# Second layer's step list with norms ahead of splits, and three scalings by ScalarE

## What was changed

1. The list. A new step `qn` at tick -14 finishes `hf` on VectorE; before, that happened at `qt` (tick -12). `rk` moves from tick +33 to +35, `ct` from +35 to +37, and the list grows by one tick.
2. New steps `xs` (tick -22) and `yn` (ticks +15 and +28) are ScalarE's: VectorE only writes the scale columns, and ScalarE applies them to the tiles. Before, VectorE applied them, and `nf` and `ln` had to be through at `xT` (-21) and `yT` (+16, +29).
3. `mt`: the masked copy of the maxima is four ScalarE activations with a column as scale instead of one VectorE multiply.
4. GpSimd's scatters for sequences 6 and 7 stand behind splits 3, 5 and 7 (6, 6 and 28 of them) instead of 5 behind every split. Gathers of sequences 1 and on wait for the last `wo`.
5. The sort of the second half is finished at J = 4 of the second stage instead of J = 0.

```diff
+        at(base - 22, ("xs", b, 0), ("xs", b, 1))
         at(base - 21, ("xT", b, 0), ("xT", b, 1))
...
         at(base - 17, ("hf", b))
+        at(base - 14, ("qn", b))
...
+        at(base + 15, ("yn", b, 0))
         at(base + 16, ("yT", b, 0))
         at(base + 23, ("wo", b, 1))
+        at(base + 28, ("yn", b, 1))
         at(base + 29, ("yT", b, 1))
         at(base + 30, ("nd", b))
-        at(base + 33, ("rk", b))
+        at(base + 35, ("rk", b))
         if b % PER == PER - 1:
-            at(base + 35, ("ct", b // PER))
+            at(base + 37, ("ct", b // PER))
...
                     if b > PER + 1:
-                        n = (b - PER - 2) * 40 + c * 5
-                        for m in range(n, n + 5):
-                            scatter(0, m // TILES, [m % TILES])
-            scatter(0, 2, range(80 - 2 * TILES, TILES))
+                        for _ in range({3: 6, 5: 6, 7: 28}.get(c, 0)):
+                            scatter(0, sent // TILES, [sent % TILES])
+                            sent += 1
+            scatter(0, 2, range(sent - 2 * TILES, TILES))
             for k in range(NT):
                 gather(0, k)
+            full(pool, ("wo", NB - 1, 1))
...
+                if kind == "xs":
+                    act.wait_ge(xscale_ready, b + 1)
+                    for c in range(a * HC, (a + 1) * HC):
+                        ins = act.activation(xn[:, c, :], X[:, b % NX, c, :], ACT.Copy, scale=xscale[:, c:c + 1])
+                    ins.then_inc(xn_ready, 1)
+                elif kind == "mt":
+                    ps = full(act, st)[96:96 + NH, 0:2 * P]
+                    for h in range(NH):
+                        ins = act.activation(QST[96:96 + NH, b % 2, h, 2 * r * P:2 * (r + 1) * P], ps, ACT.Copy, scale=own_head[96:96 + NH, h:h + 1])
+                    freed(st, ins)
+                elif kind == "yn":
+                    act.wait_ge(yscale_ready, b * 2 + f + 1)
+                    for c in range(HC):
+                        y = Y[:, b * NC + f * HC + c, :]
+                        ins = act.activation(y, y, ACT.Identity, scale=yscale[:, f, 0, c:c + 1], bias=yscale[:, f, 1, c:c + 1])
+                    ins.then_inc(y_ready, 1)
...
-                elif kind == "xT":
+                elif kind == "xs":
                     finish("nf", st[1])
...
-                elif kind == "qt" and st[2] == 0:
+                elif kind == "qn":
                     finish("hf", st[1])
...
-                elif kind == "mt":
-                    freed(st, dve.tensor_tensor(QST[96:96 + NH, b % 2, :, 2 * r * P:2 * (r + 1) * P], ps.unsqueeze(1).broadcast_to([NH, NH, 2 * P]),
-                                                own_head[96:96 + NH, :].unsqueeze(2).broadcast_to([NH, NH, 2 * P]), ALU.mult))
...
-                elif kind == "yT":
+                elif kind == "yn":
                     finish("ln", st[1], st[2])
...
-                    if J == 0 and a == 0:
+                    if J == 4 and a == 0:
                         finish("st", HALVES - 1)
```

More of the change, by code:

```diff
@@ L854, in phase_b @@
     attn1 = []
-    for n in range(-26, len(SPAN) + 17):
+    for n in range(-26, len(SPAN) + 18):
         if 0 <= n < len(SPAN):
@@ L890, in phase_b @@
                 order.append(("pv", b, r))
-        elif st[0] not in ("nf", "hf", "pre"):
+        elif st[0] not in ("nf", "hf", "qn", "pre", "xs", "yn"):
             order.append(st)
@@ L927, in phase_b @@
         rs = sb("rs", [P, 4, 48])
+        xscale = sb("xscale", [P, NC])
+        yscale = sb("yscale", [P, 2, 2, HC])
         G0 = sb("G0", [P, NT, NC, D])
@@ L934, in phase_b @@
         hb = lambda name, shape, dt=F32: held.enter_context(nc.sbuf_tensor("b_" + name, shape, dt))
+        QST = hb("QST", [P, 2, NH, T], F32R)
+        KST = hb("KST", [P, 2, KV, T], F32R)
         wqkv = hb("wqkv", [P, 2 * D])
@@ L952, in phase_b @@
         KS = hb("KS", [P, NS, KV, 3, HD])
-        QST = hb("QST", [P, 2, NH, T], F32R)
-        KST = hb("KST", [P, 2, KV, T], F32R)
         V = hb("V", [P, 2, NC, KV * HD])
@@ L982, in phase_b @@
         high_ready = sem("high_ready")
+        xscale_ready, yscale_ready = sem("xscale_ready"), sem("yscale_ready")
         pv_done, y_ready, qn_ready = sem("pv_done"), sem("y_ready"), sem("qn_ready")
@@ L1117, in split @@
                 pool.tensor_tensor(ks[:, :, 1, :], k, KS[:, c % NS, :, 0, :], ALU.subtract).then_inc(split_ready, 1)
+            sent = 0
             for b in range(NB):
@@ L1144, in _ @@
                 kind = st[0]
-                if kind == "xT":
+                if kind == "xs":
+                    _, b, a = st
+                    act.wait_ge(xscale_ready, b + 1)
[3 more added lines that the diff above has]
+                elif kind == "mt":
+                    _, b, r = st
+                    ps = full(act, st)[96:96 + NH, 0:2 * P]
[3 more added lines that the diff above has]
+                elif kind == "yn":
+                    _, b, f = st
+                    act.wait_ge(yscale_ready, b * 2 + f + 1)
[3 more added lines that the diff above has]
+                    ins.then_inc(y_ready, 1)
+                elif kind == "xT":
                     _, b, a = st
@@ L1250, in layernorm, with norm_after @@
                     yield
+            def norm_after(b, f):
+                cs = list(range(f * HC, (f + 1) * HC))
+                yield from stats(Y[:, b * NC:(b + 1) * NC, :], cs)
+                step(dve.tensor_scalar(rs[:, 3, 0:HC], mv[:, cs[0]:cs[-1] + 1, 1], 1e-5, None, ALU.add))
+                yield from rsqrt(HC)
+                if b:
+                    dve.wait_ge(y_ready, b * 2 + f - 1)
+                step(dve.tensor_copy(yscale[:, f, 0, :], rs[:, 0, 0:HC]))
+                yield
+                dve.scalar_tensor_tensor(yscale[:, f, 1, :], mv[:, cs[0]:cs[-1] + 1, 0], -1.0, rs[:, 0, 0:HC], ALU.mult, ALU.mult).then_inc(yscale_ready, 1)
+                yield
             def norm_front(b):
@@ L1262, in norm_front @@
                 yield from rsqrt(NC)
[L1263 to L1269, removed]
+                if b:
+                    dve.wait_ge(xn_ready, b * 2)
+                dve.tensor_copy(xscale[:, :], rs[:, 0, 0:NC]).then_inc(xscale_ready, 1)
+                yield
             def heads_front(b):
@@ L1418, in _ @@
                         dve.tensor_tensor(mine[:, 0, :], mine[:, 0, :], mine[:, 1, :], ALU.max).then_inc(max_ready, 1)
-                elif kind == "mt":
-                    _, b, r = st
-                    ps = full(dve, st)[96:96 + NH, 0:2 * P]
-                    freed(st, dve.tensor_tensor(QST[96:96 + NH, b % 2, :, 2 * r * P:2 * (r + 1) * P], ps.unsqueeze(1).broadcast_to([NH, NH, 2 * P]),
-                                                own_head[96:96 + NH, :].unsqueeze(2).broadcast_to([NH, NH, 2 * P]), ALU.mult))
                 elif kind == "st":
@@ L1444, in _ @@
                     dve.wait_ge(x_used, b * 2 + f + 1)
-                    mine = Y[:, b * NC:(b + 1) * NC, :]
-                    queue.append((("ln", b, f), layernorm(mine, mine, range(f * HC, (f + 1) * HC), y_ready)))
-                elif kind == "yT":
+                    queue.append((("ln", b, f), norm_after(b, f)))
+                elif kind == "yn":
                     finish("ln", st[1], st[2])
```

## The program it belongs to

```python
# third block (L1_attn): 4 query heads, 2 key heads, head size 32
h = rmsnorm(x, norm_w)
q, k, v = h @ Wq, h @ Wk, h @ Wv              # split into heads, k and v repeated
q, k = l2norm(q), l2norm(k)
attn = softmax(where(causal, (q @ k.T) * exp(log_temperature), -inf))
x = layernorm(x + (x + gate * (attn @ v) @ Wo))
# fourth block (L1_ffn): for each of three trees q, k, v
for _ in range(4):                            # depth 4: 15 nodes, 16 leaves
    cur = 2 * cur + 1 + (x . node_w[cur] + node_b[cur] >= 0)
out = relu(x @ w1[leaf] + b1[leaf]) @ w2[leaf] + b2[leaf]
x = layernorm(x + (x + softmax(q @ k.T / sqrt(128)) @ v))
```

## Baseline

| | before |
|---|---|
| time, median of 3 (lowest to highest) | 2806.76 us (2802.35 to 2807.29) |
| the profiled execution's own time | 2805.48 us |
| its span | 2803.6 us |
| TensorE matmul busy | 2501.4 us (89%) |
| VectorE busy | 1894.9 us (68%) |
| ScalarE busy | 1231.9 us (44%) |
| GpSimd busy | 518.4 us (18%) |
| granted TensorE clock, mean | 0.949 |

### Its profile

The page is one execution under the profiler, slowest core; times in us unless marked ns, Lnnn a source line. Parts: engine busy times, 40 slices in busy tenths (PEclk is TensorE's granted clock), DMA queues, the critical chain, the costliest instruction groups (busy, mean ns, idle before and its releaser), DMA issues. The chain is left out here.

```text
span 2803.6 us, 59995 instructions
## 1 busy us (share of the span) xinstructions
PE 2501.4 (89%) x21320; PEld 1976.8 (71%) x21320; DVE 1894.9 (68%) x6295; ACT 1231.9 (44%) x2417; POOL 518.4 (18%) x696
## 2 busy tenths in 40 slices
PE   4999999999999999999993698888777987798998
PEld 3888888888888888888882455545445665577776
DVE  5676676767677776776764687777856636554577
ACT  3444544445434454444541354444334543354443
POOL 2000000000000000000000111111064613777351
PEclk9999999999999999999997698999778999899999
DMA  2000000000000000000000000000022564477421
GB/s 93 2 25 25 25 25 1 25 26 25 26 1 25 25 25 8 19 26 25 9 5 27 10 9 1 9 9 9 9 76 74 165 170 124 122 217 215 131 52 32
DMA packets 168143, 135.35 MB, mean 48 GB/s; under 512 B 18785, under 2 KB 157153, under 8 KB 166369
## 3 DMA queue, kind: packets, MB, share of 16 engines
q1 hardware_dynamic: 151600, 105.40, 13.0%
q0 software_dynamic: 12288, 25.19, 3.0%
q10 hardware_dynamic: 4016, 1.38, 0.2%
HBM read 91.80 MB, written 58.98 MB: 54 GB/s over the span
## 5 line engine op out<-in xcount | busy, mean ns | idle before, releaser
L723 PE MATMUL bank<-V,PT 128*128 128x65 f32 x2048 | 255.9, 278 | 0.0
L1167 ACT ACTIVATE b_PTb<-bank,b_scal 128x512 f32<-128x512 f32 x288 | 186.1, 691 | 139.0 <-PE bank L1588 78.6
L723 PEld LDWEIGHTS bank<-V,PT 128*128 128x128 f32 x2048 | 238.2, 191 | 8.8
L1413 DVE TENSOR_REDUCE b_MX<-bank 128x1 f32<-128x512 f32 (+3 forms) x304 | 194.6, 657 | 64.6 <-PE bank L1564 36.7
L350 ACT ACTIVATE AOT<-bank 128x512 f32<-128x512 f32 x128 | 77.2, 603 | 359.6 <-PE bank L740 359.6
L332 ACT ACTIVATE tmp<-bank 128x512 f32<-128x512 f32 x264 | 166.1, 651 | 141.8 <-PE bank L681 141.8
L1103 POOL DMA_INDIRECT b_G<-sorted_out,b_POS x192 | 184.4, 961 | 226.8 <-DMA sorted_out<-b_OB 150.3
L274 POOL TENSOR_TENSOR hlo<-hT,hhi 128x512 fp32r<-128x512 f32 x17 | 27.2, 1598 | 980.6 <-ACTq L323 980.6
L1093 POOL DMA_INDIRECT sorted_in<-b_Y,b_POS x192 | 187.2, 975 | 56.2 <-issue 56.2
L551 DVE TENSOR_TENSOR PT<-bank,mask 128x512 f32<-128x512 f32 x256 | 164.2, 683 | 12.3 <-PE bank L706 12.3
L1198 ACT ACTIVATE b_Pb<-bank,b_nb 128x512 f32<-128x512 f32 x128 | 86.9, 683 | 177.9 <-DVE b_nb L1481 177.9
(11 more groups left out here) (254 smaller groups left out, 5979.1 us busy)
## 6 DMA issues: line engine op xcount, KB each, us to landing
b_WB<-c_leaves SPq DMA_DIRECT2D x288, 97.0 KB
sorted_in<-c_zero SPq DMA_DIRECT2D x96, 192.0 KB, 3.4
b_XB<-sorted_in SPq DMA_DIRECT2D x72, 256.0 KB, 3.5
sorted_out<-b_OB SPq DMA_DIRECT2D x72, 256.0 KB
xl<-L_attn_x SPq DMA_DIRECT2D x17, 256.0 KB, 2.9
x_mid<-xo SPq DMA_DIRECT2D x17, 256.0 KB, 2.0
b_X<-x_mid SPq DMA_DIRECT2D x8, 512.0 KB, 4.0
out<-b_O SPq DMA_DIRECT2D x16, 256.0 KB, 2.7
```

What stands on the lines that cost most here:

```text
L723: ins = pe.matmul(ps[h][:, j * W:(j + 1) * W], PT[:, (2 * p + h) % 4, j, :], V[:, s % 2, 8 * half + 2 * j + h, :], start=False, stop=True, ...
L1167: freed(st, act.activation(PTb[:, n % NPT, :], full(act, st)[:, :], ACT.Exp, scale=scal[:, 2:3]))
L1413: freed(st, dve.tensor_reduce(mine[:, part, h:h + heads], ps, AX.X, ALU.max))
```

## Timing with the edit

The kernel now needs 3.4% less time.

| | after |
|---|---|
| time, median of 3 (lowest to highest) | 2711.08 us (2707.75 to 2711.24) |
| ratio to before (95% interval) | 0.966 (0.9638 to 0.9682) |
| span of the profiled execution | 2706.0 us |
| TensorE matmul busy | 2466.1 us |
| VectorE busy | 1829.6 us |

What follows compares the result with a forecast made beforehand. Between about 1600 and 2320 us TensorE, walking a fixed list and stopping for late inputs, was taken as the bound. Gains of 25, 15 and 25 us less 5 us made 60 us, so 2747 us, range 2712 to 2784 us.

Steps and rivals of the forecast that it cites:

- heads' norms finished two ticks ahead of the transposes: TensorE's split transposes: five ordinary sequences each lose most of a wait of up to 7.0 us, 5 us each, 25 us.
- rank and count steps two ticks later: TensorE's 19.3 us of waits before the rank matmul for VectorE's routing go almost wholly, gaining 15 us.
- scatters no longer between the splits of sequences 6 and 7: GpSimd in sequences 6 and 7: no group of scatters ahead of each pair of splits, 25 us, part a higher clock.
- three scalings moved from VectorE to ScalarE: ScalarE, its exponentials behind it, stands still at the new steps until VectorE has finished the norms: 5 us lost.
- the two terms of the list: Waits before split transposes and rank matmul: 25 us from the earlier heads' norms and 15 us from the rank wait.
- the feared wait of ScalarE for VectorE's columns: At three points of each sequence: exponentials 4 us late at each would lose 96 us, ending near 2840 us; slower, chance 0.03.
- a part of VectorE's burst would only move and delay the maxima: VectorE in the five ordinary sequences: hence 5 us taken for each, from a wait of up to 7.0 us.
- ScalarE's prices: ScalarE's new work per sequence: sixteen activations of the 283 ns size and sixteen small ones, some 9 to 10 us.

## Looking back

### Why the prediction fell short

The kernel became 96 us faster, and 60 us had been forecast. The direction was right, and what was missing is mainly one part: moving three scalings from VectorE to ScalarE gave 34 us, where the forecast had a loss of 5 us. Term by term, each part's worth being the time that came back when it alone was put back as before (uncertain by some 8 or 9 us):

| part | forecast | measured |
|---|---|---|
| heads' norms finished two ticks ahead of the transposes | 25 us | 20 us |
| rank and count steps two ticks later (and the sort's later end) | 15 us | 11 us |
| scatters no longer between the splits of sequences 6 and 7 | 25 us | 36 us (30 us alone in the old kernel) |
| three scalings moved from VectorE to ScalarE | 5 us lost | 34 us gained |
| sum | 60 us | 96 us whole; the parts put back singly add to 101 us |

The parts add up to the whole within their uncertainty. That leaves no sizeable share for what no run took back: the gathers' wait for the last `wo`, and the new place of two tiles in SBUF.

**The step that failed** is the last term. The prediction worked out that VectorE would lose 9.9 us less about 1 us of its 62.6 us for each sequence, and then gave that no value in the sum: only a loss of 5 us stood there, for ScalarE standing still at the new steps until VectorE had its columns ready. With the three scalings put back on VectorE the kernel took 2741.0 us, 34 us more by the ratios: the term was 39 us off, against 11 us for the scatters and 9 us the other way for the two terms of the list, which are hardly outside the uncertainty. And the feared wait of ScalarE for VectorE's columns was 0.8 us in all: at the new steps VectorE had nearly always been through, and ScalarE, busy 35.5 of 80 us before, had the room. Its work grew by 11.4 us in an ordinary sequence, more than the 9 to 10 us that were forecast; no run prices that by itself, but the 34 us are what was left after it.

**How VectorE's relief reached the kernel.** VectorE is busy 78% of an ordinary stretch of the kernel before (63.2 of 80.4 us), which looks as if a quarter were spare, but its work comes in bursts that end on the path. The chain of waits ran through VectorE from 1914.8 to 1936.6 us, then through GpSimd's first splits to TensorE, which had stood for 7.0 us. Lines of that chain (start, length, what):

```profile
1914.77 1.77 DVE b_share L1433
...
1924.35 0.60 DVE b_Y L1245 x2
1924.95 0.60 DVE b_MX L1413
1925.55 0.52 DVE b_Y L1245 x2
...
1931.32 1.68 DVE b_share L1433
...
1935.16 1.42 DVE b_QN L1282 x3
...
1939.52 1.09 PE bank L1543 x4
```

After the change the same stretch of the chain begins with the first `b_share` and ends with the heads' norms in 18.4 us (1881.8 to 1900.2) instead of 21.8:

```profile
1881.82 1.77 DVE b_share L1466
...
1891.39 0.17 DVE b_yscale L1288
...
1898.24 1.98 DVE b_QN L1320 x4
...
1903.15 1.09 PE bank L1575 x4
```

Two things shortened it: the four scalings of `b_Y` (1.1 us on the chain) became one column operation of 0.17 us on it, and the second `b_share` with its multiply, 2.1 us, now comes behind the norms, because they end at an earlier step. So most of this is the earlier norms' doing, and only about 1 us of the 3.4 is the moved scalings'. With the scalings alone back on VectorE TensorE's wait for the splits was in fact no longer than with the change, 22.0 against 21.7 us, and its wait for the maxima 18.1 against 13.8 us. The lost time lay spread over the sequences: in the eight stretches from the first `wo` of sequence 0 to the second of sequence 7 TensorE was idle 10.4 us and busy 14.0 us longer than with the change. That relieving VectorE and its list gave about 34 us is shown; by which waits, and how much of it is the busy time and how much the stops for TensorE's transposes that the masked copy puts into VectorE's list (42.2 us in 17 stops with that copy alone put back), stays open.

The forecast also took it that a part of VectorE's burst would only move and delay the maxima. TensorE's wait for them did grow, from 10.1 to 13.8 us, but with the norms finished at the old step it was still 13.4 us: their earlier end did not cause it.

**The scatters.** Before, 5 scatters of nearly 1 us, with gaps of 0.3 us, stood behind each split, and between 2028 and 2110 us TensorE stood four times before the transposes, 21.3 us in all and up to 7.0 us at a time. The forecast had no group of scatters ahead of a pair of splits any more; in fact two of the four pairs of a sequence, splits 4 and 5 and splits 6 and 7, still have six scatters ahead of them. Its 25 us, "part of it a higher clock", did not say how large that part was, and 36 us came back (30 us with the scatters alone regrouped in the kernel before). With only the scatters put back, the sixth of the eight stretches, 75.9 us with the change, took 98.5, of which 12 us were TensorE's busy time alone (68.3 to 80.5 us), at a clock of 0.83 instead of 0.98. These stops were paid twice, once as idle time, once in the instructions behind them.

**The clock elsewhere.** The forecast took idle time as the gain and nothing for the clock in ordinary sequences, though the row that it read had 0.91 there. Over all eight sequences TensorE's busy time fell 32 us, a third of the gain, but only 6.6 us of it in the four ordinary ones; 21.5 us lie in the two stretches with the scatters. How it arises is seen around one stop of the kernel before, in four stretches:

```profile
1924.00:1931.10 7.10, 5.50 (x58) 2.46 (x50) 6.84 (x21) 3.79 (x6) 0.00 (x0) 1.00 0.00 0
1931.10:1938.10 7.00, 0.00 (x0) 0.00 (x0) 5.35 (x12) 0.00 (x0) 1.39 (x5) 0.75 0.00 0
1938.10:1945.00 6.90, 6.57 (x47) 4.68 (x47) 0.89 (x1) 3.53 (x6) 6.50 (x20) 0.76 0.00 0
1945.00:1960.00 15.00, 13.07 (x130) 8.67 (x128) 12.85 (x42) 6.05 (x10) 2.72 (x9) 1.00 0.01 2
```

TensorE ran at full clock (1.00), stood for 7.0 us, and the clock fell while it stood and came back only some time after it had started again: means of 0.75 and 0.76 say that it was at the lower of its two levels (1.2 of 2.4 GHz) for about half of each of these stretches, an estimate from those two means. The transposes right behind the stop took 428 ns on average, against a median of 273 ns over the kernel. The section "What's actually happening" of the Trainium skill's page "TensorE: Matmul & The Clock Gate" describes a gate that is throttled by default and that activity opens; the trace agrees, with 0.75 and 0.76 in the two stretches after 1931 us and 1.00 on either side.

**ScalarE's prices.** The forecast had taken 283 ns, the duration of a 128x128 copy without a column; with a column as scale the same size took 392 ns, with columns as scale and bias 489 ns. The section "What ACT_TABLE_LOAD costs" of the Trainium skill's page "ScalarE: Activation LUTs" states that each column operand adds about 93 ns; here the first adds 109 ns (the copy read PSUM, the scalings read SBUF) and the second 97. It made little difference to the time: in the eight stretches none of TensorE's waits is for ScalarE, and the first sequence's transposes, which do wait for its scaled input, stood 31.7 us against 30.7 us for VectorE's before.

### What to carry to other kernels

When a fixed list is walked by several engines, do not price the relief of one at nothing because its mean share of busy time leaves room or because no long wait bears its name: here an engine busy 78% of the time paid back about half of each microsecond taken from it, spread over many short waits. Putting that part back alone gave the price; one stretch of the chain of waits did not. Look for a less busy engine that walks the same list, and hand it the application of the scales while the first keeps the small columns. Keep slow issues such as indirect DMAs out from between the pieces that TensorE waits for, and price a stop of several microseconds at its length plus the slower instructions behind it (12 of the 22.6 us lost in the stretch where the scatters cost most).

### What the runs showed of the hardware

Between two kernels with the same instructions up to there (two tiles lie elsewhere in SBUF), the front of the second layer differed by 7 us, and its granted clock with it. From the first input transpose to the first `wo`, the kernel before:

```profile
1547.40:1628.10 80.70, 61.88 (x360) 41.93 (x360) 50.53 (x128) 30.56 (x61) 18.36 (x56) 0.74 0.00 1
```

and the one with only the scatters regrouped:

```profile
1543.80:1617.10 73.30, 53.39 (x361) 35.98 (x362) 50.17 (x129) 30.22 (x61) 17.60 (x54) 0.88 0.00 1
```

VectorE's work is the same to 0.4 us, and TensorE's is 8.5 us shorter at 0.88 than at 0.74. In the eight profiles this front has three clocks: 0.88 (73.3 us, this kernel and the one with only the masked copy on VectorE), 0.81 (about 75 us, the changed kernel and the three others with the two norms applied by ScalarE), and 0.74 (80.7 and 81.2 us, the kernel before and the one with all three scalings on VectorE). So the 7.5 us that the change seems to gain before the first of the eight stretches can't be put down to it, and the same holds for the first 8.6 us by which the kernel with the scalings on VectorE lags. That kernel's 34 us rest on its four timed runs (2735.0 to 2743.8 us); 24.4 us of it lie in its eight stretches (612.7 against 588.3 us), and those are the part that does not hang on the front. What decides the clock in such a stretch was not tried.
